# Tokens' weights by DMA instead of by matmul, and expert weights split once during the attention

**Profiler page.** One profiled execution on the slowest core, in us unless ns is written; L12 is line 12 of the kernel. 1 busy time (PEld: TensorE's weight loads), 2 busy tenths in 40 slices (PEclk: granted clock), 3 DMA queues, 4 the chain that ended last, 5 costly groups with the idle time before them and its releaser, 6 DMA issues. The chain is left out here.

```text
span 1264.0 us, 25602 instructions
## 1 busy us (share of the span) xinstructions
PE 1124.7 (89%) x7816; PEld 573.4 (45%) x7816; DVE 1035.8 (82%) x1996; ACT 920.2 (73%) x1741; POOL 406.6 (32%) x587
## 2 busy tenths in 40 slices
PE   4655999999999999999999975699999999999995
PEld 2321333333333333333333324477777766777773
DVE  3744999999999999999999927687877888887877
ACT  5433888878888888888888876566666667666665
POOL 2514323233223333333323233333333322333330
PEclk8867999999999999999999997799999999999998
DMA  7762233323333233323231000000000000000011
GB/s 220 203 158 64 54 89 79 95 74 84 76 88 86 72 88 79 95 71 92 71 89 39 26 27 18 11 23 24 26 26 26 26 16 21 26 26 26 25 55 34
DMA packets 74199, 79.88 MB, mean 63 GB/s; under 512 B 27636, under 2 KB 59252, under 8 KB 73588
## 3 DMA queue, kind: packets, MB, share of 16 engines
q1 hardware_dynamic: 74108, 78.73, 23.1%
HBM read 60.87 MB, written 17.04 MB: 62 GB/s over the span
## 5 line engine op out<-in xcount | busy, mean ns | idle before, releaser
L1097 DVE CUSTOM_DVE_ANT_0 junk<-ring_a,corr_add_sb 128x1024 bf16<-128x1024 f32 x512 | 601.7, 1217 | 81.4 <-PE ring_a L642 59.8
L950 ACT ACTIVATE probs<-banks 128x512 f32<-128x512 f32 x1024 | 539.8, 603 | 132.7 <-PE banks L672 132.1
L1366 POOL TENSOR_TENSOR probs<-probs,corr_mul_sb 128x256 f32<-128x256 f32 x256 | 186.5, 729 | 473.2 <-ACT probs L950 470.1
L672 PE MATMUL banks<-stack 60*128 60x128 bf16 (+3 forms) x1792 | 310.9, 291 | 23.9 <-DMA stack<-max_rows 16.8
L688 PE MATMUL banks<-probs,v_stage 128*32 128x512 f32 x2048 | 275.2, 610 | 8.6 <-issue 6.2
L672 PEld LDWEIGHTS banks<-stack 60*128 60x128 bf16 x1792 | 123.5, 94 | 310.4 <-ACT probs L950 252.8
L1013 ACT ACTIVATE hid<-banks 128x512 f32<-128x512 f32 x264 | 157.9, 598 | 131.0 <-PE banks L815 131.0
L1255 DVE TENSOR_TENSOR hid_w<-banks,hid 128x512 f32<-128x512 f32 x256 | 177.3, 693 | 86.5 <-ACT hid L1013 82.4
L629 PE MATMUL ring_a<-stack 58*128 58x512 bf16 x512 | 198.5, 390 | 39.1 <-DVE row_max L1097 24.0
L642 PE MATMUL ring_a<-stack 58*128 58x128 bf16 (+2 forms) x1280 | 200.7, 254 | 0.0
L1260 DVE TENSOR_TENSOR hid_lo<-hid_w,hid_hi 128x512 fp32r<-128x512 f32 x264 | 183.2, 694 | 0.1
(11 more groups left out here) (120 smaller groups left out, 897.0 us busy)
## 6 DMA issues: line engine op xcount, KB each, us to landing
stack<-k_dram SPq DMA_DIRECT2D x94, 96.0 KB
stack<-k_dram SPq DMA_DIRECT2D x31, 288.0 KB
u_dram<-part_raw SPq DMA_DIRECT2D x32, 256.0 KB, 2.2
w_raw<-in_w_pairs SPq DMA_DIRECT2D x64, 128.0 KB, 2.0
stack<-q_dram SPq DMA_DIRECT2D x30, 192.0 KB
stack<-q_dram SPq DMA_DIRECT2D x90, 64.0 KB
corr_add_sb<-in_corr_add SPq DMA_DIRECT2D x64, 64.0 KB, 2.8
stack<-in_k_rows SPq DMA_DIRECT2D x32, 120.0 KB
```

The lines of the kernel that those rows point to most:

```text
L672: last = nc.tensor.matmul(banks[:, entry % 3, 128 * lo:128 * lo + width], stack[64 * kh:64 * kh + ROWS_B, n % 3, kc:kc + 128], stack[64 * ...
L950: nc.scalar.activation(probs[:, s % NP_SLOTS, i, :], banks[:, b_entry["st", s, i] % 3, :], ACT.Exp).then_inc(st_free, 1)
L1097: nc.vector.tensor_tensor_reduce(out=junk[:, entry % 2, :], in0=ring_a[:, entry % 2, :], in1=corr_add[:, h, 896 - 128 * qt:896 - 128 * qt ...
L1366: nc.gpsimd.tensor_tensor(blk, blk, mul, ALU.mult).then_inc(diag_done, 1)
```

**Timings so far.**

| what | value |
|---|---|
| time, median of 3 | 1268.91 us (1266.12 to 1269.23) |
| profiled execution | 1265.82 us, span 1264.0 us |
| granted TensorE clock, mean | 0.961 |
| TensorE busy | 1124.7 us (89%) |
| VectorE busy | 1035.8 us (82%) |
| ScalarE busy | 920.2 us (73%) |
| GpSimd busy | 406.6 us (32%) |
| DMA | 79.88 MB, mean 63 GB/s |

**Reference program.**

```python
shared = jax.nn.silu(xf @ Ws_up) @ Ws_down
aff = xf @ centroids.T
_, idx = jax.lax.top_k(aff + expert_biases, 8)
w = jax.nn.sigmoid(jnp.take_along_axis(aff, idx, axis=1))
w = w / (jnp.sum(w, axis=-1, keepdims=True) + 1e-08)
cw = jnp.zeros((T, E)).at[jnp.arange(T)[:, None], idx].add(w)
h = jax.nn.silu(jnp.einsum('td,edf->etf', xf, W_up))
y = jnp.einsum('etf,efd->etd', h, W_down)
routed = jnp.einsum('etd,te->td', y, cw)
return shared + routed
```

**Change tried.** During the attention, every sixth step, one pair's weights are loaded, split by GpSimd into two parts, and stored to DRAM (`w_dram`); in the expert stage both parts come back in one transfer, and GpSimd rounds them into `w_two`, three pairs deep. The routing writes the tokens' weights in float32 to DRAM (`cw_dram`), and for each pair and half two transfers copy an expert's row of 2048 weights over 64 partitions each into `cb`, three pairs deep. The matmul by `w_sel` and the float16 split of the weights go. Up-matmuls go round four PSUM banks instead of two, the shared expert comes first in each half, and all units are unrolled.

```diff
+            def load_parts(n):
+                if n >= 3:
+                    sp.wait_ge(w_two_full, n - 2)
+                sp.dma_start(w_in[:, n % 3, :], w_dram[(n - 1) % W_SETS, :, :]
+                             ).then_inc(w_ld[n % 3], 16)
+            def load_weights_of_tokens(n):
+                half, p = divmod(n, E // 2)
+                if n >= 3:
+                    sp.wait_ge(hw_done, units_of_pairs(n - 2))
+                for e in range(2):
+                    sp.dma_start(cb[F * e:F * e + F, n % 3, :],
+                                 cw_dram[2 * p + e:2 * p + e + 1, 2048 * half:2048 * half + 2048]
+                                 .to_broadcast([F, 2048])).then_inc(cb_ld[n % 3], 16)
...
-            def up(half, pair, par, q, skip):
+            def up(v):
...
-                    pe.wait_ge(hw_done, unit - 1)
+                if v >= 4:
+                    pe.wait_ge(h_act, v - 3)
                 for m, (w, x) in enumerate(((hi, x_hi), (hi, x_lo), (lo, x_hi))):
-                    last = nc.tensor.matmul(ring_b[:, q % 2, :], w, x[:, tok:tok + 512], start=m == 0, stop=m == 2)
+                    last = nc.tensor.matmul(banks[:, v % 4, :], w, x[:, tok:tok + 512], start=m == 0, stop=m == 2)
-                if pair is not None:
-                    nc.tensor.matmul(ring_u[:, q % 2, :], w_sel[:, par, :], cw_t[:, tok:tok + 512],
-                                     start=True, stop=True).then_inc(cb_full, 1)
...
-                    nc.vector.tensor_tensor(hid_w[:, q % 2, :], ring_u[:, q % 2, :], hid[:, q % 2, :], ALU.mult
-                                            ).then_inc(hw_done, 1)
+                    if q == 0:
+                        dve.wait_ge(cb_ld[n % 3], 32 * (n // 3 + 1))
+                    nc.vector.tensor_tensor(hid_w[:, v % 2, :], cb[:, n % 3, 512 * q:512 * q + 512], hid[:, v % 2, :],
+                                            ALU.mult).then_inc(hw_done, 1)
...
+            def split_weights(m):
+                pool.wait_ge(raw_ld[m % 2], 16 * (m // 2 + 1))
+                if m >= 2:
+                    pool.wait_ge(w_cut_out[m % 2], 16 * (m // 2))
+                nc.gpsimd.tensor_copy(w_cut[:, m % 2, 0:256].bitcast(f32r), w_raw[:, m % 2, :]).then_inc(w_high, 1)
+                pool.wait_ge(w_high, m + 1)
+                nc.gpsimd.tensor_tensor(w_cut[:, m % 2, 256:512], w_raw[:, m % 2, :], w_cut[:, m % 2, 0:256], ALU.subtract
+                                        ).then_inc(w_split, 1)
...
+            for n in range(2 * W_SETS):
+                pool.wait_ge(w_ld[n % 3], 16 * (n // 3 + 1))
+                if n >= 3:
+                    pool.wait_ge(dn_done, 4 * (n - 2))
+                nc.gpsimd.tensor_copy(w_two[:, n % 3, :], w_in[:, n % 3, :]).then_inc(w_two_full, 1)
```

More of the change, by code:

```diff
@@ L73, in host_constants @@
     corr = slopes[:, None, None].astype(np.float64) * (BETA - dist)
[L74 to L77, removed]
     return {
@@ L108, in build @@
         k_dram = nc.dram_tensor("k_dram", [B, 2, HG, HD, NPART, HG, 512], bf16)
+        cw_dram = nc.dram_tensor("cw_dram", [E, T], f32)
+        w_dram = nc.dram_tensor("w_dram", [E // 2 + 1, 128, 512], f32)
         u_dram = nc.dram_tensor("u_dram", [NJ, 128, 512], f32)
@@ L131, in build @@
         rstd = sb("rstd", [128, NT])
+        w_raw = part_raw[:, 6144:7168].bitcast(f32).rearrange("p (a s) -> p a s", a=2)
+        w_cut = part_raw[:, 7168:9216].bitcast(f32).rearrange("p (a s) -> p a s", a=2)
+        w_in = part_raw[:, 6144:9216].bitcast(f32).rearrange("p (a s) -> p a s", a=3)
         u_sb = part_raw[:, 0:2048].bitcast(f32).rearrange("p (a s) -> p a s", a=2)
@@ L170, in build @@
         x_lo = sb("x_lo", [128, T], f32r)
-        cw_t = sb("cw_t", [128, T], f16)
+        cw_t = sb("cw_t", [64, 2, 512])
+        cb = sb("cb", [128, 3, 2048])
         cent_hi = sb("cent_hi", [128, 2 * E], f32r)
@@ L182, in build @@
         cw = sb("cw", [128, 2, 4, E])
[L183 to L191, removed]
+        w_two = sb("w_two", [128, 3, 512], f32r)
         hid = sb("hid", [128, 2, 512])
@@ L265, in build @@
         cw_done = sem("cw_done")
-        cw_hi_done = sem("cw_hi_done")
-        pool_chain = sem("pool_chain")
-        cw_split = sem("cw_split")
+        cw_out = [sem("cw_out0"), sem("cw_out1")]
+        cb_ld = [sem(f"cb_ld{i}") for i in range(3)]
         cwt_full = sem("cwt_full")
         cwt_sb = sem("cwt_sb")
[L271 to L274, removed]
+        raw_ld = [sem("raw_ld0"), sem("raw_ld1")]
+        w_high = sem("w_high")
         w_split = sem("w_split")
-        ws_split = sem("ws_split")
+        w_cut_out = [sem("w_cut_out0"), sem("w_cut_out1")]
+        w_two_full = sem("w_two_full")
+        w_ld = [sem(f"w_ld{i}") for i in range(3)]
         h_full = sem("h_full")
         h_act = sem("h_act")
-        cb_full = sem("cb_full")
         hw_done = sem("hw_done")
@@ L287, in build, with unit, split_of_step, units_of_pairs @@
         out_done = sem("out_done")
-        waited_pool = sem("waited_pool")
         block = ctx.enter_context(nc.Block())
         U_HALF = (E // 2 + 1) * 4
+        UNITS = 2 * U_HALF
         DOWN_LAG = 3
+        def unit(v):
+            half, r = divmod(v, U_HALF)
+            return half, r // 4 - 1, r % 4, half * (E // 2) + r // 4 - 1
+        W_SETS = E // 2 + 1
+        W_FIRST, W_EVERY = 18, 6
+        def split_of_step(s, after):
+            m, r = divmod(s - W_FIRST - after, W_EVERY)
+            return m if r == 0 and 0 <= m < W_SETS else None
+        def units_of_pairs(n):
+            return 0 if n <= 0 else (n - 1) // (E // 2) * U_HALF + ((n - 1) % (E // 2) + 2) * 4
         TILES = 32 * NG
@@ L546, in _ @@
                     max_rows_in(j)
+                m = split_of_step(s, 0)
+                if m is not None:
+                    if m >= 2:
+                        sp.wait_ge(w_split, m - 1)
+                    sp.dma_start(w_raw[:, m % 2, :], a["w_pairs"][m, :, :] if m < E // 2 else a["w_shared"]
+                                 ).then_inc(raw_ld[m % 2], 16)
+                m = split_of_step(s, 5)
+                if m is not None:
+                    sp.wait_ge(w_split, m + 1)
+                    sp.dma_start(w_dram[m, :, :], w_cut[:, m % 2, :]).then_inc(w_cut_out[m % 2], 16)
@@ new lines, in load_weights_of_tokens, with cw_to_dram @@
+            def load_weights_of_tokens(n):
[6 more added lines that the diff above has]
+                                 .to_broadcast([F, 2048])).then_inc(cb_ld[n % 3], 16)
+            def cw_to_dram(c):
+                sp.wait_ge(cwt_sb, c + 1)
+                if c % 4:
+                    sp.wait_ge(cw_out[c // 4], 16 * (c % 4))
+                sp.dma_start(cw_dram[:, 512 * c:512 * c + 512], cw_t[:, c % 2, :]).then_inc(cw_out[c // 4], 16)
@@ new lines, in _ @@
+            for i in range(2):
+                sp.wait_ge(w_cut_out[i], 16 * ((W_SETS + 1 - i) // 2))
+            for n in range(3):
+                load_parts(n)
+            for c in range(4):
+                cw_to_dram(c)
+            sp.wait_ge(cw_out[0], 16 * 4)
+            for n in range(3):
+                load_weights_of_tokens(n)
+            for c in range(4, N_CHUNK):
+                cw_to_dram(c)
+            sp.wait_ge(cw_out[1], 16 * 4)
+            for n in range(3, 2 * W_SETS):
+                load_parts(n)
+                if n < E:
+                    load_weights_of_tokens(n)
@@ L704, in project_chunk @@
                 if c == 0:
-                    pe.wait_ge(ld_late, 16 * 5)
+                    pe.wait_ge(ld_late, 16 * 4)
                 project_out(c, ring_a[:, entry % 2, 0:512], a_full)
@@ L789, in _ @@
                 if n >= 0:
-                    pe.wait_ge(cw_split, n + 1)
+                    pe.wait_ge(cw_done, n + 1)
                     if n >= 2:
@@ L793, in _ @@
                     for t in range(4):
-                        last = nc.tensor.transpose(ring_a[:, n % 2, 64 * t:64 * t + 64].bitcast(f16),
-                                                   cw_half[:, n % 2, t, :], identh[:, :])
+                        last = nc.tensor.transpose(ring_a[0:E, n % 2, 128 * t:128 * t + 128], cw[:, n % 2, t, :],
+                                                   ident32[:, :])
                     last.then_inc(cwt_full, 1)
             pe.wait_ge(cwt_sb, N_CHUNK)
-            def up(half, pair, par, q, skip):
-                p = E // 2 if pair is None else pair
-                unit = half * U_HALF + p * 4 + q
-                hi, lo = (ws_hi[:, 0:128], ws_lo[:, 0:128]) if pair is None else (w_hi[:, par, 0:128], w_lo[:, par, 0:128])
+            def up(v):
+                half, p, q, n = unit(v)
+                w = v // 4
+                hi, lo = w_two[:, w % 3, 0:128], w_two[:, w % 3, 256:384]
                 if q == 0:
[L806 to L810, removed]
-                    pe.wait_ge(hw_done, unit - 1)
+                    pe.wait_ge(w_two_full, w + 1)
+                if v >= 4:
```

(191 more changed lines are left out.)

12 lines of the change are left out of this document (2 added, 10 removed).

**Outcome.** Change in run time: +4.7%.

The changed kernel takes 1326.62 us (median of 4, 1324.71 to 1329.44), the kernel before beside it 1267.51 us: a ratio of 1.047 (95% interval 1.044 to 1.0505). It is slower by about 59 us, where 59 us less were forecast. The profiled execution took 1326.13 us, with a span of 1324.3 us.

A forecast was written before the change was run, and what follows sets the result against it. TensorE was taken to bound the expert stage; dropping one of seven matmuls in 256 of 264 units saves 59 us. 1268.9 - 59 - 2 (routing) + 1 (attention) gives about 1209 us, range 1201 to 1242.

The forecast's parts named there:

- there should be room: Expert stage DMA: the added transfers need 235 GB/s, and slices at the kernel's start show 374 to 420 GB/s.
- The way to the other side: Expert stage: 64 partitions reading one DRAM row make transfers set the pace, four units 7.1 us, kernel near 1309; slower 0.15.
- 1.39 us a unit: Expert stage: TensorE's unit falls from 1.62 us with six matmuls instead of seven; VectorE needs about 1.25, ScalarE 1.10.
- Small terms: End of routing loses three small operations, about 2 us; splits on GpSimd during the attention are allowed 1 us.

**Why the forecast of 1209 us failed.**

**The main cause: the order of two loads in the second half.** Left as it was but for that order, with the parts of a pair's weights asked for one pair earlier, the kernel took 1247.7 us instead of 1326.6. That is 79 us, more than the whole loss, and 70 of them lie in the second half, which took 209.8 us instead of 279.5 (225.2 before the change). In the second half of the tokens pair n is used one set later than in the first, because the shared expert opens each half, but the program kept one loop for both. The queue then waited for a late buffer of tokens' weights before it asked for parts that were needed sooner, and two sets (of four units each) took one round trip of 15.5 to 17.8 us: 8.5 us a set over the half, against 6.5 before. The failed step of the prediction is the one that judged the added transfers by bytes and rate alone and put their waits at nothing; it did not follow the issue queue to see which wait stands in front of which load.

**Step "there should be room", wrong.** The prediction took slices of 374 to 420 GB/s at the start of the kernel as what the transfers could reach, against a need of 235 GB/s. In the first half they gave 215 GB/s with the DMA engines 0.98 busy, and a set of four units took 6.0 us, where 5.58 were forecast. The large loads at the kernel's start write 128 partitions; each load of tokens' weights writes 64. With the same bytes written over all 128 partitions the engines were 0.64 busy at 225 GB/s, and the kernel took 1233.4 us, 14 us less than with the order mended alone, with 5.81 us a set; about half of the gain lies in the routing, half in the experts. In the routing, where such loads run almost alone, they moved 209 to 223 GB/s to 64 partitions at a time and 333 to 409 GB/s to 128. The Trainium skill, page "SBUF — State Buffer", section "Door 1: The DMA port swizzle", says that partitions 0 to 63 reach 8 of 16 ports, with an asymptote of about 218 GB/s; the trace agrees, with the 209 to 223 GB/s.

**The way to the other side, right in kind and wrong in cause.** The prediction named transfers that set the pace, with 7.1 us a set and 1309 us, because 64 partitions read the same DRAM row. Read from 64 different rows to the same partitions the loads came no faster, at 206 to 212 GB/s against 219 to 223. That 1309 us is near the result is chance: 6.0 us a set in one half and 8.5 in the other, from two other causes.

**Step "1.39 us a unit", right for TensorE, with VectorE's cost too small.** With order and transfers out of the way, six matmuls took 1.40 us, as forecast. VectorE was given about 1.25 us (its rows, 1.62 less the wait of 0.34, give 1.28) and took 1.40, so it ties with TensorE instead of leaving it slack. From the low part's start to the next weighing's start it took 0.79 us, where 0.64 had been counted, since the code lets that weighing wait until the low part is written; the wait of 0.34 us for ScalarE had hidden this. And once in each set GpSimd's cast runs beside VectorE and adds 0.23 us, so a set takes 5.81 us and not 5.58. Over 66 sets that is 15 us of the 59 that were forecast. It fits: in that run the halves are 23 and 20 us shorter than before the change, 43 us. No run took the cast away or gave the weighed values a third buffer, so this share is worked out, not tested.

**Small terms.** The attention was given 1 us and took 12.4, or 7 to 8 in the traces of three later runs with the same attention. Without the loads, splits and stores its last multiply started at 748.9 us instead of 757.3 to 762.9, and the score matmuls' wait for the row maxima fell from 20.5 to 11.4 us. The added transfers use the queue in which these maxima travel; that they, and not GpSimd's splits, delay the maxima is argued from the trace, where the queue does not wait for the splits. The routing was given -2 us and took +8.5. There the queue asks for three pairs of tokens' weights, 3 MB, between the fourth and the fifth write of the routing, and ScalarE then stands 14.18 us, until shortly before the first silu, for one of these writes:

```profile
824.61 0.58 ACT L1020 COPY cw_t<-ring_a 64x512 f32<-64x512 f32 x1 [14.18 <-DMA cw_dram<-cw_t]
```

With all partitions written at a time this wait was 8.86 us, and the stage took 60.9 us instead of 66.3 (57.8 before the change). No run moved the load behind the writes.

**What to carry to other kernels.**

When work moves to DMA, follow the issuing queue in its order through every stage, since a wait for one buffer holds back each load behind it in that queue; here an index that is off by one in half of a program cost 70 us, and the limit of the transfers themselves about 14. Read the room for a transfer from transfers of the same shape, partitions above all; where loads set the pace, as here, let each write all 128. Before an operation is taken off the busiest engine, add up what the second busiest needs back to back, with its waits for its own results and with what runs beside it.

**What the runs showed of the hardware.**

- Loads to 64 partitions at a time, one to the lower and the next to the upper half, filled the DMA engines (0.98 to 1.00) at 215 to 223 GB/s, with a fifth of the bytes going to 128 partitions; the same bytes all to 128 partitions took 0.64 to 0.65 of their time at 223 to 225 GB/s. Almost alone, in the routing, such loads moved 209 to 223 and 333 to 409 GB/s.
- Reading one 8 KB row of DRAM 64 times was not slower than reading 64 rows: 219 to 223 against 206 to 212 GB/s.
- A VectorE multiply of two SBUF operands took 0.92 us instead of 0.69 when GpSimd's cast, begun first, ran beside it: cast 940.02 to 940.70, multiply 940.32 to 941.24. In each of the 28 casts from 840 to 1000 us in that run the multiply ended 0.53 to 0.55 us after the cast, whether it had begun 0.2 or 0.7 us after the cast's start. The Trainium skill, page "SBUF — State Buffer", section "SBUF: two separate sides", says that a VectorE operation with two SBUF inputs and a GpSimd operation that reads SBUF lock each other out of a shared port pair; the trace agrees, since most of the multiply's 0.69 us always lies behind the end of the cast.
- With TensorE waiting up to 4.9 us at a time for parts, the granted clock from 1060 to 1200 us was 0.89 on the mean, between the levels of 2.4 and 1.2 GHz; with the order mended it was 1.00.
